# Two residual convolution blocks on one core: a split unit, squares on ScalarE, moved steps and fill-in matmuls

**Profile.** The page is one execution under the profiler, slowest core; times in us unless marked ns, Lnnn a source line. Parts: engine busy times, 40 slices in busy tenths (PEclk is TensorE's granted clock), DMA queues, the critical chain, the costliest instruction groups (busy, mean ns, idle before and its releaser), DMA issues.

```text
span 302.8 us, 3980 instructions
## 1 busy us (share of the span) xinstructions
PE 277.2 (92%) x1528; PEld 261.8 (86%) x1528; DVE 261.1 (86%) x378; ACT 199.5 (66%) x246; POOL 15.6 (5%) x19
## 2 busy tenths in 40 slices
PE   5698999799899996989879799999999999999991
...
DMA packets 6674, 28.18 MB, mean 93 GB/s; under 512 B 896, under 2 KB 3456, under 8 KB 5760
## 3 DMA queue, kind: packets, MB, share of 16 engines
...
q10 hardware_dynamic: 288, 0.01, 0.1%
...
## 4 chain that ended last, share of the span: by engine, by line
PE 62%; DVE 23%; ACT 8%; issue 2%; DMA 2%; SPq 1%; POOL 0%; ACTq 0%; DVEq 0%
PE ps L1025 20%; PE ps L1011 18%; PE ps L979 10%; PE ps L1014 9%; DVE vl L704 3%; DVE vf L688 3%; DVE stats L727 2%; DMA x<-x_dram 2%; PE ps L1075 2%; PE ps L1069 2%; ACT x L525 2%; ACT x L480 2%; DVE xl L831 2%; DVE y L714 2%; DVE x L826 2%
## 5 line engine op out<-in xcount | busy, mean ns | idle before, releaser
L480 ACT ACTIVATE x<-x,shift 128x784 f32<-128x784 f32 x32 | 29.9, 947 | 13.7 <-DVE x L826 13.5
L1025 PE MATMUL ps<-vh,wu0h 128*128 128x364 f32 (+1 forms) x96 | 33.6, 350 | 3.8 <-DVE vl L704 1.9
L831 DVE TENSOR_TENSOR xl<-x,xh 128x784 fp32r<-128x784 f32 x32 | 29.8, 968 | 6.1 <-ACT xh L487 6.1
L826 DVE SCALAR_TENSOR_TENSOR x<-ps,scale,x 128x784 f32<-128x784 f32 x32 | 32.6, 1026 | 1.5 <-PE ps L1014 1.4
L1025 PE MATMUL ps<-vh,wu0l 128*128 128x364 f32 (+1 forms) x96 | 32.9, 343 | 0.0
L1025 PE MATMUL ps<-vh,wu1l 128*128 128x364 f32 (+1 forms) x96 | 32.0, 333 | 0.0
L1025 PE MATMUL ps<-vh,wu1h 128*128 128x364 f32 (+1 forms) x96 | 31.9, 333 | 0.0
L868 DVE SCALAR_TENSOR_TENSOR x<-ps,scal,x 128x784 f32<-128x784 f32 x31 | 31.4, 1025 | 0.0
L1025 PE MATMUL ps<-vl,wu0h 128*128 128x364 f32 (+1 forms) x96 | 31.4, 335 | 0.0
L621 DVE TENSOR_TENSOR xl<-x,xh 128x1568 fp32r<-128x1568 f32 x14 | 24.9, 1779 | 3.9 <-ACT xh L342 3.8
L386 ACT ACTIVATE vh<-vf 128x784 fp32r<-128x784 f32 x16 | 13.8, 861 | 18.7 <-DVE vf L688 17.9
...
## 6 DMA issues: line engine op xcount, KB each, us to landing
...
```

The costliest lines, as they stand in the source:

```text
L480: nc.scalar.activation(x_quad(q, c), x_quad(q, c), ACT.Relu, bias=shift3[:, c:c + 1]).then_inc(x1_ready, 1)
L826: nc.vector.scalar_tensor_tensor(x_quad(q, c), ps[:, bank:bank + 2, 0:N], scale3[:, c:c + 1], x_quad(q, c), ALU.mult, ALU.add).then_inc(s_ ...
L831: nc.vector.tensor_tensor(pair(xl[:, c, :]), x_quad(q, c), pair(xh[:, c, :]).bitcast(F32), ALU.subtract).then_inc(xl_ready, 1)
L1025: return nc.tensor.matmul(by_row(ps[:, bank, 0:N])[:, :, a:RW - b], wu[part][:, TILE[k] + dw, :], by_row(v[:, k, :])[:, :, b:RW - a], star ...
```

**Old kernel.**

| | us |
|---|---|
| timed runs | 302.54, 302.75, 304.80 |
| median | 302.75 |
| profiled execution, its own time | 304.5 |
| span in the profile, first to last instruction | 302.8 |
| TensorE, VectorE, ScalarE, GpSimd busy | 277.2, 261.1, 199.5, 15.6 |

**Computes.**

```python
out = relu(bn(conv1x1(x, w1) + b1))        # 512 -> 128 channels, mean and variance over the batch
out = relu(bn(conv3x3(out, w2) + b2))      # 128 -> 128
out = bn(conv1x1(out, w3) + b3)            # 128 -> 512
x = relu(x + softplus(residual_scale) * out)
# second block, no normalisation:
out = conv1x1(x, v1) + bias1b
out = conv3x3(out + bias2a, v2) + bias2b
out = conv1x1(out + bias3a, v3) + bias3b
x = relu(out * rscale + rbias + x)
```

**Change tried.**

- Tiles 1 and 3 of unit 0 are loaded from ScalarE's queue, ahead of `par` and `scal`; SP loads tiles 0 and 2. Unit 1 is split tile by tile as unit 0 is. `half_g`, which needs `par`, moves to the end of the first convolution.
- The first part of the low half of `wu0` moves ahead of the last `bn_stats` of the first convolution, the second part ahead of `v0_sums(0)`. The zeroes of the padded buffers are written by GpSimd.
- In the first 3x3 `y2_last` sums up its results through an accumulator, and ScalarE squares and sums each finished quad (`square2`, the last quad in two halves). `y2_stats` is gone. The second `v0_low` of a quad follows the first one directly, a quad ahead. The second normalisation takes mean and variance from the sums and the sums of squares.
- `high_a2(2)` comes after the first three of the relus and splits.
- Dummies: 11 for 10 at the start, 6, 3 and 1 between the tiles of unit 0, 10 ahead of unit 1, 30 for 28 after the first convolution, 26 for 22 after the 3x3, 3 between the first two transposed batches, 2 ahead of the `smat` product, 8 ahead of the `z` product, 2 for 8 ahead of `conv_a(0, 3)`.

New buffers and semaphores are left out here (`squares`, `sum2s`, `square2s`, `total2`, `mean2`, and `x1h_ready`, `x1l_ready`, `y2e_ready`, `square_ready`).

```diff
...
@@ -253,7 +259,7 @@
             sync.dma_start(raw[:, 0:CT], w0_in[:, 0:CT]).then_inc(w0_loaded, 16)
-            for c in range(CT):
+            for c in (0, 2):
@@ -265,7 +271,7 @@
                 load_x(u)
-            sync.wait_ge(xl0_ready, U - 2)
+            sync.wait_ge(xl0_ready, U - 3)
@@ -296,6 +302,9 @@
             pool.wait_ge(conv1_done, U)
+            for b in range(2):
+                nc.gpsimd.memset(padded(a1p[b])[:, 0, N:N + RW], 0.0)
+                nc.gpsimd.memset(padded(a1p[b])[:, 1, 0:RW], 0.0).then_inc(pad_ready, 1)
@@ -327,6 +336,8 @@
         def _(act):
+            for c in (1, 3):
+                act.dma_start(x[:, 0, c, :], x_in[:, 0, c, :]).then_inc(x0_loaded[c], 16)
@@ -348,10 +359,12 @@
                 nc.scalar.activation(xs0[0][0][:, c, :], x[:, 0, c, :], ACT.Copy).then_inc(x0h_ready, 1)
-            for u in range(1, U - 1):
+            act.wait_ge(x_loaded[1], 16)
+            for c in range(CT):
+                nc.scalar.activation(xs0[1][0][:, c, :], x[:, 1, c, :], ACT.Copy).then_inc(x1h_ready, 1)
+            for u in range(2, U - 1):
                 split_high(u)
-                if u >= 2:
-                    evacuate1(u - 2)
+                evacuate1(u - 2)
@@ -390,6 +403,19 @@
+
+            def square2(q):
+                act.wait_ge(y2_ready, q + 1)
+                if q > 0:
+                    act.wait_ge(square_ready, q)
+                nc.scalar.activation(squares[:, :], y[:, q, :], ACT.Square, accum_out=square2s[:, q:q + 1]).then_inc(square_ready, 1)
+            def square2_last(k):
+                act.wait_ge(*((y2e_ready, Q) if k == 0 else (y2_ready, Q)))
+                act.wait_ge(square_ready, Q - 1)
+                part = slice(k * N, k * N + N)
+                nc.scalar.activation(squares[:, part], y[:, Q - 1, part], ACT.Square, accum_out=square2s[:, Q - 1 + k:Q + k]).then_inc(square_ready, 1)
@@ -403,6 +429,8 @@
                     normalise1(q + 2)
+                if q > 0:
+                    square2(q - 1)
@@ -419,6 +447,8 @@
                     nc.scalar.activation(wa1[0][:, :, :], raw1[:, 0:CT, :], ACT.Copy).then_inc(wah_ready, 1)
+            square2_last(0)
+            square2_last(1)
@@ -530,10 +560,10 @@
                 nc.scalar.activation(half, half, ACT.Relu, bias=bias_y[:, 0:1]).then_inc(y_ready, 1)
-            high_a2(2)
             relu1(0, 0)
             relu1(0, 1)
             high_x(0, 0)
+            high_a2(2)
@@ -617,7 +647,7 @@
             def split_low(u):
-                dve.wait_ge(xh0_ready, u)
+                dve.wait_ge(xh0_ready, u - 1)
@@ -628,13 +658,12 @@
                 nc.vector.tensor_tensor(xs0[0][1][:, c, :], x[:, 0, c, :], xs0[0][0][:, c, :].bitcast(F32), ALU.subtract).then_inc(x0l_ready, 1)
-            dve.wait_ge(par_loaded, 32)
-            for i, c in enumerate((G1, G2)):
-                nc.vector.tensor_scalar(half_g[:, i:i + 1], par[:, c:c + 1], -0.5, None, ALU.mult).then_inc(half_ready, 1)
-            for u in range(1, U - 1):
+            for c in range(CT):
+                dve.wait_ge(x1h_ready, c + 1)
+                nc.vector.tensor_tensor(xs0[1][1][:, c, :], x[:, 1, c, :], xs0[1][0][:, c, :].bitcast(F32), ALU.subtract).then_inc(x1l_ready, 1)
+            for u in range(2, U - 1):
                 split_low(u)
-                if u >= 2:
-                    gather1(u - 2)
+                gather1(u - 2)
@@ -649,6 +678,13 @@
                 gather1(u)
+            dve.wait_ge(par_loaded, 32)
+            for i, c in enumerate((G1, G2)):
+                nc.vector.tensor_scalar(half_g[:, i:i + 1], par[:, c:c + 1], -0.5, None, ALU.mult).then_inc(half_ready, 1)
+            dve.wait_ge(u0h_ready, 2)
+            u0h_outer, u0l_outer = (wu0[i][:, 0:6, :].rearrange("p (a b) n -> p a (b n)", a=2) for i in range(2))
+            nc.vector.tensor_tensor(u0l_outer, raw[:, CT:CT + TAPS, :].rearrange("p (a b) n -> p a (b n)", a=3)[:, 0:3:2],
+                                    u0h_outer.bitcast(F32), ALU.subtract).then_inc(u0l_ready, 1)
@@ -677,9 +713,7 @@
             batch_norm(1, col(B1), half_g[:, 0:1], col(BE1), scale1[:, :], shift1[:, :])
-            for b in range(2):
-                nc.vector.memset(padded(a1p[b])[:, 0, N:N + RW], 0.0)
-                nc.vector.memset(padded(a1p[b])[:, 1, 0:RW], 0.0).then_inc(pad_ready, 1)
+            nc.vector.tensor_tensor(flat(wu0[1][:, 6:12, :]), flat(us0[:, :, :]), flat(wu0[0][:, 6:12, :]).bitcast(F32), ALU.subtract).then_inc(u0l_ready, 1)
@@ -718,21 +752,14 @@
                 m = ps[:, 4 * (q % 2) + 3, 0:N]
-                nc.vector.scalar_tensor_tensor(y[:, q, 0:N], m, 0.5, y[:, q, 0:N], ALU.mult, ALU.add)
-                nc.vector.scalar_tensor_tensor(y[:, q, N:NQ], m, -0.5, y[:, q, N:NQ], ALU.mult, ALU.add).then_inc(y2_ready, 1)
-            def y2_stats(q):
-                dve.wait_ge(y2_ready, q + 1)
-                for u in (2 * q, 2 * q + 1):
-                    nc.vector.bn_stats(stats[:, u, :], y_unit(u)).then_inc(stats_done, 1)
-            dve.wait_ge(u0h_ready, 2)
-            u0h_outer, u0l_outer = (wu0[i][:, 0:6, :].rearrange("p (a b) n -> p a (b n)", a=2) for i in range(2))
-            nc.vector.tensor_tensor(u0l_outer, raw[:, CT:CT + TAPS, :].rearrange("p (a b) n -> p a (b n)", a=3)[:, 0:3:2],
-                                    u0h_outer.bitcast(F32), ALU.subtract).then_inc(u0l_ready, 1)
+                nc.vector.scalar_tensor_tensor(y[:, q, 0:N], m, 0.5, y[:, q, 0:N], ALU.mult, ALU.add,
+                                               accum_out=sum2s[:, 2 * q:2 * q + 1]).then_inc(y2e_ready, 1)
+                nc.vector.scalar_tensor_tensor(y[:, q, N:NQ], m, -0.5, y[:, q, N:NQ], ALU.mult, ALU.add,
+                                               accum_out=sum2s[:, 2 * q + 1:2 * q + 2]).then_inc(y2_ready, 1)
             v0_sums(0)
-            nc.vector.tensor_tensor(flat(wu0[1][:, 6:12, :]), flat(us0[:, :, :]), flat(wu0[0][:, 6:12, :]).bitcast(F32), ALU.subtract).then_inc(u0l_ready, 1)
             v0_low(0, 0)
+            v0_low(0, 1)
@@ -743,13 +770,10 @@
                     y2_last(q - 1)
-                v0_low(q, 1)
                 if q + 1 < Q:
                     v0_sums(q + 1)
-                if q > 0:
-                    y2_stats(q - 1)
-                if q + 1 < Q:
                     v0_low(q + 1, 0)
+                    v0_low(q + 1, 1)
@@ -770,9 +794,16 @@
             y2_last(Q - 1)
-            y2_stats(Q - 1)
-            dve.wait_ge(stats_done, 2 * U)
-            batch_norm(2, col(B2), half_g[:, 1:2], col(BE2), scale2[:, :], shift2[:, :])
+            dve.wait_ge(y2_ready, Q)
+            chain(nc.vector.reduce_sum(total2[:, 0:1], sum2s[:, :], AXIS.X))
+            chain(nc.vector.tensor_scalar(mean2[:, 0:1], total2[:, 0:1], 1.0 / COUNT, None, ALU.mult))
+            nc.vector.tensor_tensor(mean2[:, 1:2], mean2[:, 0:1], mean2[:, 0:1], ALU.mult)
+            nc.vector.scalar_tensor_tensor(mean_off[:, 0:1], mean2[:, 0:1], col(B2), col(B2), ALU.add, ALU.subtract).then_inc(mean_ready, 1)
+            dve.wait_ge(square_ready, Q + 1)
+            chain(nc.vector.reduce_sum(total2[:, 1:2], square2s[:, :], AXIS.X))
+            chain(nc.vector.scalar_tensor_tensor(var_eps[:, 0:1], total2[:, 1:2], 1.0 / COUNT, mean2[:, 1:2], ALU.mult, ALU.subtract))
+            nc.vector.tensor_scalar(var_eps[:, 0:1], var_eps[:, 0:1], 0.0, EPS, ALU.max, ALU.add).then_inc(var_ready, 1)
+            scale_shift(2, 1, half_g[:, 1:2], col(BE2), scale2[:, :], shift2[:, :])
@@ -979,8 +1010,9 @@
                 return last
-            def by_tile(bank, split, ready):
+            def by_tile(bank, split, ready, dummies=(0, 0, 0, 0)):
                 for c in range(CT):
+                    keep_warm(dummies[c], BANKS - 1)
@@ -988,11 +1020,12 @@
             pe.wait_ge(warm_ready, 1)
-            keep_warm(10, BANKS - 1)
+            keep_warm(11, BANKS - 1)
             pe.wait_ge(w1l_ready, 1)
-            by_tile(0, xs0[0], x0l_ready).then_inc(conv1_done, 1)
-            for u in range(1, U - 1):
-                pe.wait_ge(xl0_ready, u)
+            by_tile(0, xs0[0], x0l_ready, (6, 3, 1, 0)).then_inc(conv1_done, 1)
+            by_tile(1, xs0[1], x1l_ready, (10, 0, 0, 0)).then_inc(conv1_done, 1)
+            for u in range(2, U - 1):
+                pe.wait_ge(xl0_ready, u - 1)
@@ -1000,7 +1033,7 @@
             by_tile(XS - 1, xs0[XS - 1], x15l_ready).then_inc(conv1_done, 1)
-            keep_warm(28, BANKS - 1)
+            keep_warm(30, BANKS - 1)
@@ -1054,7 +1087,7 @@
             pe.wait_ge(y2_ready, Q - 1)
-            keep_warm(22, 0)
+            keep_warm(26, 0)
@@ -1079,6 +1112,8 @@
                 turn(i)
+                if i == 0:
+                    keep_warm(3, BANKS - 1)
@@ -1103,8 +1138,10 @@
             last.then_inc(m3_done, 1)
+            keep_warm(2, SZ + 1)
             pe.wait_ge(smat_ready, 1)
```

(3 more changed lines are left out.)

10 lines of the change are left out of this document (8 added, 2 removed).

**Effect.** Change in run time: -3.5%.

The changed kernel takes **293.18 us**, the median of four runs from 292.68 to 294.52, against 303.38 (302.54 to 304.8) for the kernel before: a ratio of 0.965, 95% interval 0.960 to 0.970. The forecast was 292.4. The profiled execution took 293.06, with a span of 291.1, 11.7 less than the profile of the kernel before.

A forecast was written before the change was run, and what follows sets the result against it. VectorE was taken to set the 3x3's pace, and TensorE to be busy throughout from 172 us. Terms summing to 11.2 us gave 293.3 from the profiled execution or 291.6 from 302.75; the forecast was 292.4, range 289.5 to 297.

The forecast's parts named there:

- The 3x3: First 3x3: TensorE instead of VectorE sets the pace, at 6.12 us a quad; 5.4 us won.
- the clock: First quad of the 3x3: more dummies and an earlier start keep TensorE's clock up; 1.8 us won.
- VectorE's part: 3x3: VectorE's load per quad falls from 6.61 to 5.8 us, under TensorE's 6.12; 3.6 us won.
- Accumulators and squares: 3x3: accumulator reads at 0.08 us per half of y2_last, a ScalarE square at 1.1 a quad with its read.
- The start: First convolution: earlier unit 1, its split by tile and shorter VectorE waits win 2.0 us, from 1.3 to 2.4.
- The landing: Start: loads spread over two queues bring unit 1 earlier; 0.65 us taken, from 0 to 1.5.
- Between the first 1x1 and the 3x3: Memsets moved to GpSimd let the first normalisation start earlier; 0.4 us won.
- The second normalisation: After the 3x3: bn_stats and bn_aggr leave the path, a half square and small operations join; 0.2 us, from -0.2 to 0.4.
- The moments: Transposes after the second normalisation: added dummies hold TensorE's clock; 0.5 us won, from 0 to 1.1.
- The last 1x1 and the first relus: Fewer dummies and relus first remove VectorE's waits, dummies before smat and z cost 0.5; net 2.7 us, from 1.8 to 3.1.
- (2): Rival: the clock falls anyway at the 3x3's first quad and in the moments; 294.7 us, chance 0.14.
- (4): Rival: the front and the relus give half, landings no earlier, dummies before smat and z in the way; 294.8 us, chance 0.08.

The follow-up runs named there:

- b_dummies: The kernel before with only the change's dummies from the end of the first 1x1 on: 300.52 us, ratio 0.988.
- a_cold: The changed kernel without the dummies behind the first 1x1, behind the 3x3 and behind the first transposed batch: 296.78 us, ratio 0.976.
- a_stats_back: The changed kernel with the second normalisation's statistics by bn_stats on VectorE again, without accumulators and squares: 296.38 us, ratio 0.978.
- a_low_late: The changed kernel with the second v0_low of each quad back behind y2_last: 297.22 us, ratio 0.981.
- before_again: The kernel before, unchanged, profiled a second time: 303.62 us, ratio 0.999.
- b_stage_alone: The kernel before with only the accumulators, squares and the early second low half of the 3x3: 296.69 us, ratio 0.974.
- n_all: The changed kernel with later wu0 copies on ScalarE, fewer dummies ahead of smat and z, three low-half subtractions on GpSimd: 292.99 us, ratio 0.962.
- a_old_dummies: The changed kernel with the dummies of the kernel before: 294.48 us, ratio 0.973.

**Why the prediction was right, and where only the sum was.**

**The 3x3, 5.4 forecast, 5.05 measured: the sum held, both terms had the wrong size.** The forecast gave the clock 1.8 and VectorE's part 3.6. With the clock held, the old stage takes 54.02 (b_dummies), so the slow first quad cost 0.6 there: VectorE set the pace, and the rest of TensorE's loss vanished in its own waits. In the new stage, where TensorE leads, the same loss costs 1.57 (a_cold). The other 4.43 (54.02 to 49.59) is VectorE's part. Its working, load per quad against TensorE's 6.12, was too short. By the runs, from 54.02: the early low half alone gives 1.98 (52.04, a_stats_back; all of it in the first quads, where TensorE runs 126 matmuls without a break), the statistics alone 0.76 (53.26, a_low_late), both 4.43. Without the statistics moved, VectorE's load of 6.6 to 6.7 holds; without the low half moved, the loop of 6.63 through ScalarE's queue does. The prediction had the moved half only as a convenience for TensorE.

**Accumulators and squares** cost what I said or less: 0.08 for a read, of which the step between the halves shows nothing (0.49; without it 0.48, at 110.64 before the change); a square 0.86 and a read of 0.20.

**The start, 2.0 forecast, 1.36 measured or nothing.** Here the prediction was wrong. The landing (0.65) is refuted: unit 1 was read at 9.64 instead of 9.49. VectorE's waits did shrink as worked out, 0.82 to nothing and 1.41 to 0.87, but before_again has the same 0.87 and no 0.82 with the old code: they belonged to an execution that went through 12 to 16 us at 1.2 GHz. What sets the stage is the landing of unit 1: from its first read to the last `bn_stats` are 38.5 to 38.6 us in eleven of the fourteen profiles, with the old code and the new, and 40.0 and 39.5 in the two with 0.50 from 12 to 16 us (before and b_stage_alone; n_all, with its copies moved, has 38.8). So the split and the two queues won nothing where the clock held. The dummies, priced at nothing, did something: from 8 to 20 us the clock is 1.00 in all nine profiles that have them in this stage and 0.57 to 0.88 in the five that don't. So the start is worth up to 1.5 where the clock would have stayed low long enough, and nothing elsewhere. Whether the split alone would do as much isn't shown: a_old_dummies, without these dummies, has its 38.6 at 0.73 from 8 to 20 us, but no profile of the new code was at 1.2 GHz as long as those two.

**Between the first 1x1 and the 3x3**: 0.31 of 0.4, as worked out. **The second normalisation**: 0.68 instead of 0.2; `var_eps` is ready 2.3 us after the start of the last `y2_last` instead of 2.9, since ScalarE squares the first half while VectorE passes to the second one and to the mean. **The moments**: 0.97 to 1.18 instead of 0.5; the clock holds throughout. Either part of the change would have done: the shorter way to the second normalisation cuts TensorE's idle time from 1.94 to 1.26 without the new dummies (a_old_dummies), the new dummies cut it to 1.30 without the shorter way (b_dummies), and both profiles show 1.00 there.

**The last 1x1 and the first relus**: 3.3 and 0.4 lost, close to the 3.2 and 0.5. But dummies and order share it. From `sum1(0, 0)` to the dense stretch: 31.3 before, 28.8 with the dummies alone (b_dummies, 135.43 to 164.20), 29.4 with the order alone (a_old_dummies, 129.95 to 159.31), 28.0 with both. Of what the dummies give, 1.5 is the clock behind the `z` product: b_stage_alone, with the old order and the old dummies, kept it there and took 29.8 (131.18 to 160.95).

**The rivals.** (2), that the clock falls anyway, failed in the profiled execution, but its argument against, that 1.89 was needed to lose the clock, doesn't stand: b_stage_alone held it behind 1.90, and the kernel before lost it behind 0.78 ahead of `z`. (4) came half true: its front, landings no earlier, but not its relus. The dummies before `smat` and `z` cost 0.4, within the forecast.

So the mechanism in the 3x3, the largest term, was right in that TensorE sets the pace after the change, though it missed the loop; and that the whole sum came within 0.8 us of the time was partly luck: a start and a clock term that were too large made up for parts of VectorE, the second normalisation and the moments that were too small. Nor do the parts simply add up. By the medians b_stage_alone wins 8.1 (304.83 - 296.69) and b_dummies 4.0 (304.53 - 300.52), together more than the 10.2 of the whole change (303.38 - 293.18), but the intervals of the two are too wide to show it. The traces do in one place: from the second normalisation to `m3` each of the two takes 15.1 us, as the whole change does, against 16.1 and 16.3 in the kernel before, so both count the same fall of the clock.

**What stays open**: what decides in a given execution whether the clock falls behind an idle time just under 2 us.
